# The first batch's query halves: four VectorE operations moved to ScalarE

## The diff under test

VectorE's `queries()` goes, with its place in VectorE's order between `cross_inputs(1)` and `weight_shifted(2)`. ScalarE's `queries(0)`, which made only half m = 1, makes both halves, m = 0 first, at the place it had. The two semaphores become one.

```diff
                 def queries(b):
                     act.wait_ge(s["zeros"], 1)
-                    for m in range(NE) if b else (1,):
+                    for m in range(NE):
                         act.wait_ge(s["q_ps"], NE * b + m + 1)
                         for q in range(QUAD):
                             last = act.activation(qz[:, b, m, q], (W0, W1)[m][:, 0:TOK], ACT.Identity, bias=bq4[:, q, m:m + 1],
                                                   scale=own4[:, q:q + 1])
-                        last.then_inc(s["qz_a"], 1)
+                        last.then_inc(s["qz"], 1)
...
-                def queries():
-
-                    dve.wait_ge(s["q_ps"], 1)
-                    for q in range(QUAD):
-                        last = dve.tensor_scalar(qz[:, 0, 0, q], W0[:, 0:TOK], own4[:, q:q + 1], bq4[:, q, 0:1],
-                                                 ALU.mult, ALU.add)
-                    last.then_inc(s["qz_d"], 1)
-
...
                 cross_inputs(1)
-                queries()
                 weight_shifted(2)
                 weight_clipped(1)
                 key_max(0)
...
-                        ps = (w0, w1)[m].take(*(("qz_a", 2 * b + m) if b or m else ("qz_d", 1)))
+                        ps = (w0, w1)[m].take("qz", NE * b + m + 1)
...
                     if kc == 0 and u == 0:
-                        pe.wait_ge(s["qz_d"], 1)
-                        pe.wait_ge(s["qz_a"], 2 * b + 1)
+                        pe.wait_ge(s["qz"], NE * (b + 1))
                         pe.wait_ge(s["kT"], NE * (b + 1))
```

More of the change, by code:

```diff
@@ L158, in decoder_layer @@
             "k_ps", "kT", "v_ps", "v", "masks",
-            "c_var", "c_rstd", "c_xn", "c_xnT_ps", "c_xnT", "q_ps", "qz_d", "qz_a",
+            "c_var", "c_rstd", "c_xn", "c_xnT_ps", "c_xnT", "q_ps", "qz",
             "sc", "max", "less", "exp", "sum", "den", "den_a", "prob", "pv", "oT", "y", "f_stats", "res", "f_xn",
```

## The computation

```python
h = h + self_attention(layernorm(h))
Q = split_heads(layernorm(h) @ Wq + bq)
K, V = split_heads(ctx @ Wk + bk), split_heads(ctx @ Wv + bv)
energy = where(mask == 0, -1e10, Q @ K.T / sqrt(16))
h = h + (softmax(energy) @ V) @ Wo + bo
h = h + ffn(layernorm(h))      # gate, up, down, fake-quantised weights and inputs
```

## The kernel as it stood

| | |
|---|---|
| median of 3 runs (lowest to highest) | 135.15 us (134.79 to 144.85) |
| the profiled execution's own time | 134.49 us |
| its span (slowest core, core 4) | 132.8 us |
| spans of the eight cores | 131.9 to 132.8 us |
| granted TensorE clock, mean by core | 0.955 to 0.974 |
| PE busy | 109.4 us (82%) |
| DVE (VectorE) busy | 101.5 us (76%) |
| POOL (GpSimd) busy | 75.6 us (57%) |
| ACT (ScalarE) busy | 64.3 us (48%) |

### Its profile

One profiled execution on the slowest core, in us unless ns is written; L12 is line 12 of the kernel. 1 busy time (PEld: TensorE's weight loads), 2 busy tenths in 40 slices (PEclk: granted clock), 3 DMA queues, 4 the chain that ended last, 5 costly groups with the idle time before them and its releaser, 6 DMA issues.

```text
span 132.8 us, 3058 instructions; the slowest of 8 cores (131.9 to 132.8 us)
## 1 busy us (share of the span) xinstructions
PE 109.4 (82%) x1250; PEld 84.0 (63%) x1250; DVE 101.5 (76%) x206; ACT 64.3 (48%) x117; POOL 75.6 (57%) x72
## 2 busy tenths in 40 slices
PE   6999799989996998988969999996667329676981
PEld 6998676557774985736735567595435129556970
DVE  6834899619974967978598989999979599069971
ACT  3001471854568074089884936835561562260630
POOL 6590000299273099567999999990595730983000
PEclk9999999999999999999999999999999955999999
DMA  4899999400000000000000000000000000000002
GB/s 116 165 309 366 298 247 335 158 6 5 0 0 0 5 0 2 0 0 7 0 0 0 0 5 0 0 5 0 0 0 5 0 2 0 0 5 0 0 5 69
DMA packets 2412, 7.02 MB, mean 53 GB/s; under 512 B 268, under 2 KB 492, under 8 KB 2014
## 3 DMA queue, kind: packets, MB, share of 16 engines
q1 hardware_dynamic: 2386, 6.81, 17.0%
q10 hardware_dynamic: 12, 0.02, 0.2%
HBM read 6.59 MB, written 0.23 MB: 51 GB/s over the span
## 4 chain that ended last, share of the span: by engine, by line
POOL 34%; PE 31%; DVE 16%; issue 12%; ACT 5%; POOLq 0%; DVEq 0%
POOL pr L280 15%; PE W L974 6%; POOL w_t L255 6%; POOL q_w L260 5%; PE W L1133 3%; POOL w_r L269 3%; POOL w_t L267 3%; DVE w_t L436 2%; PE M L1119 2%; PE HO L974 2%; PE M L1261 2%; POOL ctxT L293 2%; PE W L1014 1%; DVE a_qzb L478 1%; ACT aw L857 1%
## 5 line engine op out<-in xcount | busy, mean ns | idle before, releaser
L974 PE MATMUL W<-still 128*128 128x128 bf16 x326 | 24.1, 238 | 1.3 <-DVE still L341 1.1
L255 POOL TENSOR_TENSOR w_t<-raw_w,w_inv 128x1024 f32<-128x1024 f32 x6 | 11.6, 1934 | 22.9 <-DVE w_inv L430 21.2
L974 PEld LDWEIGHTS W<-still 128*128 128x128 bf16 x326 | 22.4, 109 | 2.9 <-DVE still L341 1.1
L280 POOL TENSOR_TENSOR pr<-ex_room,rden 125x896 f32<-125x896 f32 x12 | 21.6, 1842 | 0.0
L260 POOL TENSOR_TENSOR q_w<-w_r,w_sc 128x1024 bf16<-128x1024 bf16 x6 | 11.5, 1911 | 7.2 <-DVE w_r L453 7.2
L512 DVE TENSOR_REDUCE negmax<-scores 125x56 bf16<-125x896 f32 x12 | 13.0, 1086 | 2.9 <-PE scores L1174 2.7
L822 ACT ACTIVATE ex_room<-scores 125x896 f32<-125x896 f32 x12 | 10.9, 909 | 7.6 <-PE scores L1183 7.6
L518 DVE TENSOR_REDUCE den<-ex_room 125x56 f32<-125x896 f32 x12 | 12.7, 1069 | 1.2 <-ACT ex_room L822 1.2
L1174 PE MATMUL scores<-qz,kT 64*125 64x224 f32 x96 | 12.3, 375 | 0.0
L974 PE MATMUL HO<-still 128*128 128x128 bf16 x152 | 10.9, 234 | 0.0
L1174 PEld LDWEIGHTS scores<-qz,kT 64*125 64x125 f32 x96 | 8.1, 183 | 4.0 <-issue 4.0
(11 more groups left out here) (223 smaller groups left out, 232.1 us busy)
## 6 DMA issues: line engine op xcount, KB each, us to landing
raw_w<-ffn_w SPq DMA_DIRECT2D x3, 1024.0 KB, 11.4
aw<-a_w SPq DMA_DIRECT2D x4, 256.0 KB, 6.1
cw<-c_w SPq DMA_DIRECT2D x4, 256.0 KB, 12.3
ctxT<-ctx_t SPq DMA_DIRECT2D x2, 375.0 KB, 11.5
mask<-mask_t SPq DMA_DIRECT2D x1, 328.1 KB
xs<-x SPq DMA_DIRECT2D x1, 224.0 KB, 3.4
out<-xn SPq DMA_DIRECT2D x2, 112.0 KB, 1.9
w_t<-bias_cols ACTq DMA_DIRECT2D x1, 4.0 KB
```

Source lines behind the costliest of these rows:

```text
L255: pool.tensor_tensor(blocks(w_t[:, i % 2]), blocks(piece(raw_w, i)), spread(piece_blocks(w_inv, i), WC // BLK), ALU.mult).then_inc(s["w_t" ...
L280: pool.tensor_tensor(pr[:, kc, :, q].rearrange("p h t -> p t h"), ex[:, i % 4], rden[:, i].unsqueeze(2).to_broadcast([KP, HALF, H]), ALU.m ...
L974: pe.matmul(ps[:, 0:P], still[:], still[:], start=True, stop=True, skip_group_check=True)
```

## Expected

The bound was a chain from both query halves through TensorE's first score step, exponential, sum and rounding to GpSimd's product; 0.94 us later, less 0.1 to 0.2 us, made about +0.8 us, so 135.9 us, range 134.9 to 136.8.

## On the chip

New time over old: 1.0075, so slower.

| | before | after |
|---|---|---|
| median of 20 runs | 134.92 us (134.17 to 144.85) | 136.00 us (135.20 to 137.82) |
| the profiled execution's own time | 134.49 us | 135.55 us |
| its span (slowest core, core 4) | 132.8 us | 133.8 us |
| DVE busy | 101.5 us | 99.0 us |
| ACT busy | 64.3 us | 65.6 us |

The ratio after to before is 1.0075, with a 95% interval of 1.0048 to 1.0103: the change made the kernel slower by about 1.0 us (0.0075 x 134.92), and VectorE's 2.5 us less busy time bought nothing.

A forecast was written before the change was run, and what follows sets the result against it.

The forecast's parts named there:

- The sum of 0.8 us: Whole kernel: 0.94 us later first score step, less 0.1 to 0.2 us for small gaps, about +0.8 us.
- The eight copies take 2 x 1.45 = 2.90 us, 0.94 us more than the pair.: First batch's query copies: ScalarE makes both halves from 50.46 us, done at 53.36 instead of 52.42.
- The score step starts 0.94 us later.: TensorE's first score step waits for both query halves, so it starts 0.94 us later.
- VectorE clips the earlier weight piece up to 1 us sooner: VectorE, freed of 1.30 us of copies, clips up to 1 us sooner; GpSimd, which waited 1.56 us, starts sooner too.
- What VectorE and GpSimd gain is spent in a longer wait before the product.: GpSimd's 1.79 us wait before the product at 60.50 ends through the first exponential, so it lengthens by the gain.
- The shift arrives whole, less 0.1 to 0.2 us for small gaps.: From GpSimd's product onward: the 0.94 us delay reaches the end, less 0.1 to 0.2 us for later small gaps.
- The strongest way to the other side: VectorE's copies count, and the time is 134.2 us.: Chain before the scores: VectorE's 1.30 us of copies count, not the score step; about 134.2 us, no chance of its own.

## Review

### Why the prediction was right, and the step that missed

The prediction gave 135.9 us and the kernel took 136.00 us; the change cost 1.0 us or 0.75%. The main cause is that TensorE's first score step waits for all the copies of the first batch's queries, and that these are now made in a row by ScalarE and not side by side by two engines. ScalarE's eighth copy ended 0.90 us later, the first score matmul came 0.79 us later, and GpSimd's weight product that hangs on the first exponential came 0.79 us later. With VectorE's four copies put back beside ScalarE's eight (into a spare tile) the product stayed at 14.70 us after the start of GpSimd's third weight piece, as in the changed kernel; with ScalarE's added four left out it was at 13.80 us, and before the change at 13.91. With the eight copies as they are and only TensorE's wait for them moved behind the first mask matmuls, which do not read them, the product came back from 14.70 to 14.15 us. All positions below count from that same start (line 255).

That 135.9 lies 0.1 us from 136.00 is partly luck. The sum of 0.8 us was put on a median of three runs, 135.15 us, where twenty gave 134.92; the start was 0.2 us too high and the shift 0.2 us too small.

- *The eight copies take 2 x 1.45 = 2.90 us, 0.94 us more than the pair.* Right. They took 2.80 us and ended 0.90 us later. A copy on its own shows as 0.44 to 0.49 us in the trace, but eight in a row take 0.35 us each; a count times the length of one (0.45 us) would have given 3.6 us. By the Trainium skill, "ScalarE: Activation LUTs", section "Rules for kernel authors", an activation whose bias is a column of values, one per partition, costs about 0.3 us and 0.83 ns per element, which as an estimate makes 0.39 us for 112 elements; these copies read their scale from such a column too, and the trace has 0.44 to 0.49 us for one and 0.35 us for each in a row, and the latter is what adds up.
- *The score step starts 0.94 us later.* Right in kind, 0.15 us too long: it was 0.79 us. Of the difference 0.04 us lies in the copies and 0.11 us in the shorter way from the last copy to TensorE, 0.10 us where it was 0.21. With VectorE's copies back and one semaphore for both halves it stayed at 0.10 us, so the copies did not cause it. The change's one semaphore in place of two is what is left; it was not changed alone, so this is not shown.
- *VectorE clips the earlier weight piece up to 1 us sooner.* This step missed: it came 0.10 us sooner (7.66 against 7.76 us after the third weight piece starts). VectorE did begin its shift step (line 436) about 2 us sooner, but both its inputs lie in SBUF, and so do those of GpSimd's steps, and their lengths and ends show that the two took turns. VectorE's step took 1.22 us where GpSimd was not ahead of it. Here it showed as 2.57 us, from 49.29 to 51.86, and ended 1.08 us after GpSimd's step of line 267 (50.78). Then GpSimd's step of line 269, issued at 50.86, showed as 2.99 in place of 2.14 us. The gain was lost in GpSimd's longer step. In the kernel before, GpSimd's line 269 came first and VectorE's step ended, again, 1.08 us after it (54.43 after 53.35); with VectorE's four copies put back, the lengths were those again (2.13 and 2.75 us). This agrees with the Trainium skill, "SBUF — State Buffer", section "SBUF: two separate sides": a VectorE operation with two SBUF inputs and a GpSimd operation that reads SBUF exclude each other, and the one that starts first holds the pair to its end.

The lines of core 4 before the change (start, length, engine, line; the third piece starts at 46.59):

```profile
51.21 2.14 POOL L269 TENSOR_TENSOR w_r<-w_mag,w_t 128x1024 bf16<-128x1024 bf16 x1
51.68 2.75 DVE L436 SCALAR_TENSOR_TENSOR w_t<-w_mag,w_t 128x1024 f32<-128x1024 bf16 x1
...
54.35 0.41 DVE L453 TENSOR_SCALAR w_r<-w_r 128x1024 bf16<-128x1024 bf16 x1
```

- *What VectorE and GpSimd gain is spent in a longer wait before the product.* Right, and it also made the miss harmless: GpSimd's idle time there went from 1.79 to 2.69 us. With VectorE's copies back, the product did not move by more than 0.02 us.
- *The shift arrives whole, less 0.1 to 0.2 us for small gaps.* It arrived, but by other terms. GpSimd's next weight product, 34.1 us after its third piece starts, was still 0.80 us late on every core. But VectorE's line 436 is issued within 0.04 us of that same product (line 260, about 80 us into the span), and one of them has to wait for the other. On five of eight cores before, GpSimd went first, and VectorE's step took 3.0 us; on seven of eight after, VectorE went first and took 1.22 us. The core ends its normalisations 0.3 us sooner in the second case. Like cores compared (54.36 against 55.16, and 54.69 against 55.52) the shift there is 0.8 us; for core 4 it is 0.5 us, because it changed sides.

The lines of core 4 for that, before (start, length, engine, line):

```profile
80.69 1.91 POOL L260 TENSOR_TENSOR q_w<-w_r,w_sc 128x1024 bf16<-128x1024 bf16 x1
80.69 2.99 DVE L436 SCALAR_TENSOR_TENSOR w_t<-w_mag,w_t 128x1024 f32<-128x1024 bf16 x1
...
85.50 0.55 POOL L249 TENSOR_TENSOR rstd<-varp,minus_half 112x1 f32<-112x1 f32 x1 [0.23 <-DVE varp L386]
```

and after:

```profile
81.14 1.22 DVE L436 SCALAR_TENSOR_TENSOR w_t<-w_mag,w_t 128x1024 f32<-128x1024 bf16 x1
81.16 2.96 POOL L260 TENSOR_TENSOR q_w<-w_r,w_sc 128x1024 bf16<-128x1024 bf16 x1
...
85.75 0.54 POOL L249 TENSOR_TENSOR rstd<-varp,minus_half 112x1 f32<-112x1 f32 x1
```

- *The strongest way to the other side: VectorE's copies count, and the time is 134.2 us.* It was right to doubt it. The recorded chain before did run through those copies, 50.46 to 51.76, and on through line 436 to GpSimd. But GpSimd had another wait behind it, 1.79 us long, that ended through the scores. The chain view does not show that wait, as two events came close: it goes from VectorE's rounding (line 443, at 58.75) back to a GpSimd product that had ended at 58.71. In every kernel here, and on every core, line 443 begins 1.00 to 1.01 us after the sum ahead of it in VectorE's order, while that GpSimd product stays at 10.10 to 10.21 us; so the sum sets it, and with it the scores. Taking VectorE's copies away, with none added to ScalarE, moved the product by 0.11 us, and the end (median 85.77 against 86.15 us) by 0.4 us, part of it the turn-taking told above.

What stays open is the last 0.2 us between the 0.79 us of the path and the 1.0 us measured, which lies inside the interval (0.65 to 1.39 us). In the profiled execution the slowest core had something of its own in the tail. This is core 4, by stretches (length, busy time and count of PE, PEld, DVE, ACT and POOL, granted clock, DMA share, GB/s), before:

```profile
103.00:113.00 10.00, 5.16 (x47) 4.67 (x47) 7.84 (x23) 4.67 (x7) 3.85 (x5) 0.66 0.00 1
113.00:121.00 8.00, 4.85 (x60) 3.66 (x58) 3.48 (x7) 3.27 (x5) 6.97 (x4) 1.00 0.01 2
```

and after:

```profile
103.00:113.00 10.00, 5.13 (x50) 4.55 (x50) 8.25 (x23) 4.67 (x7) 4.12 (x5) 0.83 0.00 1
113.00:121.00 8.00, 5.89 (x48) 4.15 (x46) 2.38 (x5) 2.64 (x5) 6.48 (x4) 0.79 0.01 2
```

Before, the granted clock was low within the first stretch (0.66 in the mean) and full in the second. After, part of the low time fell into the second stretch: 1.00 from 113 to 115 us, 0.50 from 116 to 118 (the level of 1.2 GHz), 1.00 again from 119. There TensorE makes the second batch's gate and up products; the first pairs of these matmuls took 1.06 us in place of 0.59, and TensorE's busy time in the stretch rose from 4.85 to 5.89 us with fewer matmuls (48 for 60). Core 4's last weight product came at 73.52 us, on cores 2, 5 and 7 at 72.54 to 72.58; its end at 87.57, theirs at 86.54 to 86.60. This does not explain the other late cores. On cores 0, 3 and 6 (ends at 87.28, 87.54 and 87.40) the same pairs took 0.59 us, and the delay was there earlier: the transposes ahead of them (line 1242) began at 63.27 to 63.60 us, against 62.60 to 62.73 on the other five. Late ends also stand on cores 0 and 7 before (86.46 and 86.62 against 85.82 at the least) and on two of the ten cores with the copies of half m = 0 left out (86.71 and 86.95 against 85.67), so they do not need the shift; whether the shift of 0.79 us makes them more frequent (four of eight cores after, two of eight before) was not tested.

### What to carry to other kernels

Find the event that several branches join at, and ask when its last input is ready. Here work moved from an engine that was 76% busy to one that was 48% busy and had 4.38 us of idle time just behind, and the kernel lost, because two engines side by side became one in a row ahead of a join. A wait that shrinks at one place (GpSimd's, from 1.56 to 0.60 us) proves no gain until the next wait of the same engine is looked at (from 1.79 to 2.69 us). And what does not read the late data should be issued ahead of the wait for it: the mask matmuls moved in front of it gave back 0.55 of the 0.79 us at GpSimd's product.

### What the runs showed of the hardware that had not been expected

- Where VectorE's step with two SBUF inputs and a GpSimd step take turns, the time of waiting stands in the length of the instruction and not in the idle time before it. The same step of VectorE (line 436) took 1.22 us with the turn its own and 2.57 to 3.01 us behind GpSimd; GpSimd's line 260 took 1.91 or 2.97 us, its line 269 2.14 or 2.99 us. Freeing VectorE early can so lengthen a step of GpSimd.
- Where two such steps are issued within 0.04 us of each other, which goes first differs from core to core in one execution (GpSimd on five of eight cores before, on one of eight after), and here it moves the end of the core's normalisations by 0.3 us.
- The way from ScalarE's last copy to TensorE's first matmul was 0.21 us with two semaphores for the copies of the two engines, and 0.10 us with one for all. Whether the semaphores are the reason was not tested alone.
